# Building a routing table with one segmented scan and group-wide comparisons

### What is the reference?

```python
def _L0_ffn_ref(h, gate_w, gate_b, W1, b1, W2, b2):   # E = 8, K = 2, CAP = 640
    probs = jax.nn.softmax(x @ gate_w.T + gate_b, axis=-1)
    topk_prob, topk_idx = jax.lax.top_k(probs, K)
    for c in range(K):
        idx, prb = topk_idx[:, c], topk_prob[:, c]
        oh = jax.nn.one_hot(idx, E, dtype=jnp.int32)
        pos = jnp.take_along_axis(jnp.cumsum(oh, axis=0) - 1, idx[:, None], axis=1)[:, 0]
        keep = pos < CAP
        buf_idx = jnp.where(keep, idx * CAP + pos, n_slots)
        xbuf = jnp.zeros((n_slots, Dm), x.dtype).at[buf_idx].set(x, mode='drop')
        hmid = jax.nn.relu(jnp.einsum('ecd,edf->ecf', xbuf.reshape(E, CAP, Dm), W1) + b1[:, None, :])
        yb = jnp.einsum('ecf,efd->ecd', hmid, W2) + b2[:, None, :]
        y = y + ytok * (prb * keep.astype(prb.dtype))[:, None]      # ytok: yb gathered by buf_idx
x = x + 0.5 * _L0_ffn_ref(_layernorm(x), ...)
x = x + _L0_attn_ref(_layernorm(x), ...)
x = x + 0.5 * _L0_ffn_ref(_layernorm(x), ...)
```

### Which lines change?

- `choose` keeps the rank number of the chosen expert (`sel`), and `route` compares it with the ranks to make `oh`, now with tiles innermost.
- 16 scans of 32 columns over a copy of the counts become one scan of 512 columns read from PSUM, with a factor of 0 at the first tile of each expert. `upper` holds -1 under the diagonal instead of 1 above it, so that one operation gives the place.
- The caps, bases and row counts are worked out on GpSimd.
- In each group one VectorE operation makes `inlow` (1,024 columns) and one makes `hot` (640 columns, now bf16); GpSimd's subtraction and ScalarE's Abs and Relu are gone. ScalarE writes both pieces of `inblock`: four activations of 160 columns scaled by the tile number, and one of 640 columns scaled by the partition number.
- A third piece of the table, 80 columns wide, sums `hot` of the second choices alone; `pick` is read from it.

```diff
...
-    lg, pr, w1, red, oh, top = B["lg"][:, ts, :], B["pr"][:, ts, :], B["w1"][:, ts, :], B["red"][:, :, ts], B["oh"][:, :, ts, :], B["top"][:, :, ts]
+    lg, pr, w1, red, sel, top = B["lg"][:, ts, :], B["pr"][:, ts, :], B["w1"][:, ts, :], B["red"][:, :, ts], C["sel"][:, :, ts], C["top"][:, :, ts]
...
-        link(V.tensor_reduce(red[:, 2, :], w1, AX.X, ALU.max))
-        link(V.tensor_tensor(oh[:, c, :, :], w1, bc(red[:, 2, :]), ALU.is_equal))
+        link(V.tensor_reduce(sel[:, c, :], w1, AX.X, ALU.max))
         if c == 0:
-            link(V.scalar_tensor_tensor(pr, oh[:, 0, :, :], -2.0, pr, ALU.mult, ALU.add))
+            link(V.tensor_tensor(w1, w1, bc(sel[:, 0, :]), ALU.is_equal))
+            link(V.scalar_tensor_tensor(pr, w1, -2.0, pr, ALU.mult, ALU.add))
...
-            V.memset(zcol[:, :], 1.0)
+            link(V.memset(runs[:, :, :, :], 1.0))
+            V.memset(runs[:, :, :, 0], 0.0)
...
+            for c in range(TOPK):
+                last = V.tensor_tensor(oh[:, c, :, :], C["rank"][:, :].unsqueeze(2).to_broadcast([P, EXPERTS, TT]),
+                                       C["sel"][:, c, :].unsqueeze(1).to_broadcast([P, EXPERTS, TT]), ALU.is_equal)
+            link(last)
             V.tensor_copy(ohb[:, :, :, :], oh[:, :, :, :]).then_inc(ohb_ok, 1)
             V.tensor_scalar(halves[:, :, :].rearrange("p t c -> p c t"), top[:, :, :], 0.5, None, ALU.mult).then_inc(w_ok, 1)
             dve.wait_ge(cum_ok, 1)
-            f = lambda a: a[:, :, :, :].rearrange("p c t e -> p (c t e)")
-            link(V.tensor_copy(f(tot), PS[:, 1, :]))
-            for c in range(TOPK):
-                for e in range(EXPERTS):
-                    last = V.tensor_tensor_scan(inc[:, c, :, e], zcol[:, :], tot[:, c, :, e], 0.0, ALU.mult, ALU.add)
-            link(last)
-            link(V.tensor_tensor(f(pos), PS[:, 0, :], f(inc), ALU.add))
-            link(V.scalar_tensor_tensor(f(pos), f(pos), -1.0, f(tot), ALU.add, ALU.subtract))
+            f = lambda a: a[:, :, :, :].rearrange("p c e t -> p (c e t)")
+            V.tensor_tensor_scan(f(inc), f(runs), PS[:, 1, :], 0.0, ALU.mult, ALU.add).then_inc(summed, 1)
+            dve.wait_ge(summed, 1)
+            link(V.scalar_tensor_tensor(f(pos), PS[:, 0, :], -1.0, f(inc), ALU.add, ALU.add))
             link(V.scalar_tensor_tensor(f(oh), f(pos), float(CAP), f(oh), ALU.is_lt, ALU.mult))
-            link(V.tensor_scalar(kept[:, :, :], inc[:, :, TT - 1, :], float(CAP), None, ALU.min))
-            link(V.tensor_tensor(kept[:, 0, :], kept[:, 0, :], kept[:, 1, :], ALU.add))
-            V.tensor_copy(R["rows"][:, :], kept[:, 0, :])
-            link(V.tensor_scalar(base[:, 0, :], C["region"][:, :], -float(DROPPED), None, ALU.add))
-            link(V.tensor_scalar(base[:, 1, :], inc[:, 0, TT - 1, :], float(CAP), -float(DROPPED), ALU.min, ALU.add))
-            link(V.tensor_tensor(base[:, 1, :], base[:, 1, :], C["region"][:, :], ALU.add))
-            for c in range(TOPK):
-                link(V.tensor_tensor(w1[:, :, :], pos[:, c, :, :],
-                                     base[:, c, :].unsqueeze(1).to_broadcast([P, TT, EXPERTS]), ALU.add))
-                link(V.tensor_tensor(w1[:, :, :], w1[:, :, :], oh[:, c, :, :], ALU.mult))
-                link(V.tensor_reduce(slot[:, c, :], w1[:, :, :], AX.X, ALU.add))
+            dve.wait_ge(base_ok, 4)
+            link(V.tensor_tensor(pos[:, :, :, :], pos[:, :, :, :], base[:, :, :].unsqueeze(3).to_broadcast([P, TOPK, EXPERTS, TT]), ALU.add))
+            link(V.tensor_tensor(f(pos), f(pos), f(oh), ALU.mult))
+            link(V.tensor_reduce(slot[:, :, :], pos[:, :, :, :].rearrange("p c e t -> p c t e"), AX.X, ALU.add))
             link(V.tensor_scalar(slot[:, :, :], slot[:, :, :], float(DROPPED), None, ALU.add))
             link(V.tensor_copy(slot_u[:, :, :], slot[:, :, :]))
             flat = lambda a: a[:, :, :].rearrange("p c t -> p (c t)")
             link(V.tensor_tensor(flat(low_u), flat(slot_u), masks[:, 0, :].bitcast(U32), ALU.bitwise_and))
+            V.tensor_copy(low_g[:, :, :].rearrange("p t c -> p c t"), low_u[:, :, :])
             link(V.tensor_copy(low[:, :, :], low_u[:, :, :]))
             link(V.tensor_tensor(high[:, :, :], slot[:, :, :], low[:, :, :], ALU.subtract))
-            link(V.tensor_scalar(high[:, :, :], high[:, :, :], 1.0 / P, None, ALU.mult))
-            dve.sem_inc(place_ok, 1)
+            link(V.tensor_scalar(high_g[:, :, :].rearrange("p t c -> p c t"), high[:, :, :], 1.0 / P, None, ALU.mult))
             dve.wait_ge(counted, 2)
             for i in range(TT // (NH * GT)):
                 for g in range(NH):
                     dve.wait_ge(hot_used, i * NH + (g + 1))
-                    for a in range(GT):
-                        for c in range(TOPK):
-                            t = bass.ds(i * (NH * GT) + (g * GT + a), 1)
-                            last = V.tensor_scalar(inlow[:, g, a, c, :], count_b[:, :], low[:, c, t], None, ALU.is_equal)
-                    dve.wait_ge(abs_ok, i * (2 * NH) + (2 * g + 2))
-                    for c in range(TOPK):
-                        no = tile_no[:, c, bass.ds(i * (NH * GT) + g * GT, GT)]
-                        last = V.tensor_tensor(inblock[:, g, c, :, 0, :], hot[:, g, c, :, :],
-                                               no.unsqueeze(2).to_broadcast([P, GT, BLOCKS]), ALU.mult)
-                    last.then_inc(hot_ok, 1)
+                    ts = slice(i * (NH * GT) + g * GT, i * (NH * GT) + (g + 1) * GT)
+                    V.tensor_tensor(inlow[:, g, :, :, :].rearrange("p a c l -> p (a c) l"),
+                                    count_b[:, :].unsqueeze(1).to_broadcast([P, GT * TOPK, P]),
+                                    low_g[:, ts, :].rearrange("p a c -> p (a c)").unsqueeze(2).to_broadcast([P, GT * TOPK, P]), ALU.is_equal)
+                    V.tensor_tensor(hot[:, g, :, :, :].rearrange("p a c s -> p (a c) s"),
+                                    count[:, 0:BLOCKS].unsqueeze(1).to_broadcast([P, GT * TOPK, BLOCKS]),
+                                    high_g[:, ts, :].rearrange("p a c -> p (a c)").unsqueeze(2).to_broadcast([P, GT * TOPK, BLOCKS]),
+                                    ALU.is_equal).then_inc(hot_ok, 1)
             dve.wait_ge(tab_ok, 1)
...
-            V.tensor_scalar(R["pick"][:, :, 0], tab[:, 1, :], float(TOKENS), None, ALU.is_lt)
-            link(V.tensor_scalar(R["pick"][:, :, 1], tab[:, 1, :], float(TOKENS), None, ALU.is_ge))
-            link(V.scalar_tensor_tensor(tab[:, 1, :], R["pick"][:, :, 1], -float(TOKENS), tab[:, 1, :], ALU.mult, ALU.add))
             link(V.tensor_copy(R["dest"][:, :], tab[:, 1, :]))
             both = masks[:, 1, 0:1].bitcast(U32).to_broadcast([P, BLOCKS])
             V.tensor_tensor(R["token"][:, :], R["dest"][:, :], both, ALU.bitwise_and)
+            V.tensor_copy(R["pick"][:, :, 1], PS[:, 2, 2 * BLOCKS:3 * BLOCKS])
+            V.tensor_scalar(R["pick"][:, :, 0], PS[:, 2, 2 * BLOCKS:3 * BLOCKS], -1.0, 1.0, ALU.mult, ALU.add)
...
-            gp.wait_ge(counted, 2)
-            gp.wait_ge(place_ok, 1)
-            for i in range(TT // (NH * GT)):
-                for g in range(NH):
-                    gp.wait_ge(hot_used, i * NH + (g + 1))
-                    for c in range(TOPK):
-                        t = bass.ds(i * (NH * GT) + g * GT, GT)
-                        last = G.tensor_tensor(hot[:, g, c, :, :], count[:, 0:BLOCKS].unsqueeze(1).to_broadcast([P, GT, BLOCKS]),
-                                               high[:, c, t].unsqueeze(2).to_broadcast([P, GT, BLOCKS]), ALU.subtract)
-                    last.then_inc(apart_ok, 1)
+            gp.wait_ge(summed, 1)
+            G.tensor_scalar(base[:, 0, :], C["region"][:, :], -float(DROPPED), None, ALU.add)
+            G.tensor_scalar(kept[:, :, :], inc[:, :, :, TT - 1], float(CAP), None, ALU.min).then_inc(base_ok, 1)
+            G.tensor_scalar(base[:, 1, :], inc[:, 0, :, TT - 1], float(CAP), -float(DROPPED), ALU.min, ALU.add).then_inc(base_ok, 1)
+            gp.wait_ge(base_ok, 2)
+            G.tensor_tensor(base[:, 1, :], base[:, 1, :], C["region"][:, :], ALU.add).then_inc(base_ok, 1)
+            G.tensor_tensor(kept[:, 0, :], kept[:, 0, :], kept[:, 1, :], ALU.add).then_inc(base_ok, 1)
+            gp.wait_ge(base_ok, 4)
+            G.tensor_copy(R["rows"][:, :], kept[:, 0, :])
         @block.scalar
         def _(act):
             for i in range(TT // (NH * GT)):
                 for g in range(NH):
-                    act.wait_ge(apart_ok, i * NH + (g + 1))
-                    one = hot[:, g, :, :, :].rearrange("p c a s -> p (c a) s")
-                    nc.scalar.activation(one, one, ACT.Abs).then_inc(abs_ok, 1)
-                    act.wait_ge(abs_ok, i * (2 * NH) + (2 * g + 1))
-                    nc.scalar.activation(one, one, ACT.Relu, scale=-1.0, bias=1.0).then_inc(abs_ok, 1)
-                    act.wait_ge(abs_ok, i * (2 * NH) + (2 * g + 2))
```

(59 more changed lines are left out.)

### Where does the old version spend its time?

The page is one execution under the profiler, slowest core; times in us unless marked ns, Lnnn a source line. Parts: engine busy times, 40 slices in busy tenths (PEclk is TensorE's granted clock), DMA queues, the critical chain, the costliest instruction groups (busy, mean ns, idle before and its releaser), DMA issues. The chain is left out here.

```text
span 1997.4 us, 31103 instructions
## 1 busy us (share of the span) xinstructions
PE 1666.9 (83%) x10794; PEld 1375.7 (69%) x10796; DVE 1641.7 (82%) x2899; ACT 981.8 (49%) x1609; POOL 1312.9 (66%) x823
## 2 busy tenths in 40 slices
PE   5279999996578698988889988998786299999996
PEld 5179999995245465656566565655664299999996
DVE  5857777666479999999999999999996777777675
ACT  2433333331266676776667667776642433333331
POOL 2247646547378888888888887888852447555455
PEclk8589999998779799899989999899897599999998
DMA  6344434343444444454444444454523634444331
GB/s 205 96 118 105 93 75 101 83 75 38 147 143 149 149 134 157 143 153 137 153 142 148 150 152 144 132 156 142 152 81 102 195 74 102 81 90 90 79 69 23
DMA packets 161098, 237.57 MB, mean 119 GB/s; under 512 B 29482, under 2 KB 85408, under 8 KB 160416
## 3 DMA queue, kind: packets, MB, share of 16 engines
q1 hardware_dynamic: 130208, 198.84, 31.8%
q0 software_dynamic: 30720, 36.53, 11.3%
HBM read 202.57 MB, written 38.34 MB: 121 GB/s over the span
## 5 line engine op out<-in xcount | busy, mean ns | idle before, releaser
L1531 POOL TENSOR_TENSOR m_dB<-m_DTU,m_BC 128x1024 f32<-128x1024 f32 x256 | 603.1, 2362 | 150.3 <-DVE m_HS L1627 77.4
L1627 DVE TENSOR_TENSOR_SCAN PS<-PS,m_ST,m_dB 128x512 f32<-128x512 f32 x448 | 553.3, 1273 | 26.3 <-POOL m_dB L1531 26.3
L1284 ACT ACTIVATE PS<-m_DT,m_A 128x512 f32<-128x512 f32 x512 | 332.1, 681 | 197.9 <-DVE m_ST L1643 197.6
L1259 PEld LDWEIGHTS PS<-keep_ident,m_G 128*128 128x128 f32 x2048 | 254.1, 150 | 154.8 <-issue 71.2
L1259 PE MATMUL PS<-keep_ident,m_G 128*128 128x128 f32 x2048 | 294.4, 290 | 56.7 <-POOL m_G L1520 37.0
L1634 DVE TENSOR_TENSOR m_G<-PS,m_BC 128x512 f32<-128x512 f32 x448 | 298.3, 673 | 0.0
L635 PE MATMUL PS<-e_xh,e_wh 128*128 128x256 f32 x1008 | 290.0, 288 | 0.0
L692 ACT ACTIVATE e_hh<-e_u 128x512 fp32r<-128x512 f32 x252 | 156.2, 633 | 271.0 <-DVE e_u L748 267.7
L635 PE MATMUL PS<-e_xl,e_wh 128*128 128x256 f32 x1008 | 284.2, 282 | 0.0
L635 PE MATMUL PS<-e_xh,e_wl 128*128 128x256 f32 x1008 | 284.1, 282 | 0.0
L653 PE MATMUL PS<-e_wh,e_hh 128*128 128x256 f32 x1008 | 281.5, 279 | 0.0
(11 more groups left out here) (246 smaller groups left out, 3033.6 us busy)
## 6 DMA issues: line engine op xcount, KB each, us to landing
m_BC<-bc_rows SPq DMA_DIRECT2D x512, 256.0 KB, 3.8
layer_raw<-w SPq DMA_DIRECT2D x64, 512.0 KB, 3.8
xrows<-r_xn SPq DMA_DIRECT2D x9, 512.0 KB, 4.6
keep_X<-x SPq DMA_DIRECT2D x4, 1024.0 KB, 9.6
sums<-keep_X SPq DMA_DIRECT2D x4, 1024.0 KB, 11.2
out<-keep_X SPq DMA_DIRECT2D x4, 1024.0 KB, 11.1
keep_X<-sums SPq DMA_DIRECT2D x3, 1024.0 KB, 13.4
e_xin<-xrows,e_gix POOLq DMA_INDIRECT x160, 3.2
```

The source lines that it names most:

```text
L1259: last = M(PS[:, B_Y + j, ts], G[:, n % NG, j, ts], C["ident"][:, :], is_transpose=True, start=False, stop=(s == DS - 1 and a == CTT - 1))
L1284: return nc.scalar.activation(out, in_, func, **kw)
L1531: G_.tensor_tensor(dB[:, s % 2, :, :], DTU[:, es, :], BC[:, s % NBC, 0:1, :].to_broadcast([P, 2, CT]), ALU.mult).then_inc(dB_ok, 1)
L1627: V.tensor_tensor_scan(HS[:, :] if on_pool(n, j) else state(n, j), state(n, j), dB[:, s % 2, j, :], ST[:, s, e:e + 1], ALU.mult, ALU.add). ...
```

### How long did it take before?

| | before |
|---|---|
| median of 3 runs | 2003.51 us (2001.9 to 2014.19) |
| the profiled execution, its own time | 1999.26 us |
| its span in the profile | 1997.4 us |
| mean granted TensorE clock | 0.913 of full speed |
| PE busy | 1666.9 us (83%) |
| DVE busy | 1641.7 us (82%) |
| ACT busy | 981.8 us (49%) |
| POOL busy | 1312.9 us (66%) |
| first `route`: first table operation on DVE to first operation of `experts` | 58.25 to 97.75 us |
| second `route`: first operation to first operation of `experts` | 1540.20 to 1581.76 us |

### Did it help?

New time over old: 0.9883, so faster.

| | before | changed |
|---|---|---|
| median | 2002.70 us (4 runs, 2001.02 to 2014.19) | 1983.61 us (4 runs, 1979.76 to 1994.02) |
| ratio | | 0.9883, 95% interval 0.9843 to 0.9923 |
| the profiled execution, its own time and span | 1999.26, 1997.4 us | 1994.02, 1992.2 us |
| PE, DVE busy | 1666.9, 1641.7 us | 1681.0, 1615.9 us |
| ACT, POOL busy | 981.8, 1312.9 us | 974.2, 1290.3 us |

The kernel is 19 us (1.2%) faster by its medians. (The prediction started from 2003.51 us, the median of the first three executions; a fourth makes it 2002.70.) The ratios given under the experiments are against 18 further executions of the kernel before, median 2006.8 us (1999.47 to 2018.28), and leave out two slow executions, at a lower clock, of 2568.64 us (the kernel before) and 2133.69 us (the front alone).

The account below looks back on a forecast made before the run. The prediction took one chain through VectorE to bound the two routing stretches. Savings of 3.2 us before the comparisons, 5.5 in the loop and 0.3 in the tail made 9 a route, 18 in all: 2003.5 - 18 = 1985.5 us, range 1979 to 1994.

Parts of the forecast that it names:

- the slow rate: Comparison loop: VectorE's comparisons beside GpSimd take 5.49 us for 1,024 columns; broadcasting both operands might keep that.
- That the routes lie on the path, once each, and what is saved there shortens the kernel: Both routing stretches: nearly everything waits for one VectorE chain, so savings shorten the kernel once per route; the rest stays.
- Before the comparisons, 3.2 us a route: Routing ahead of the loop: one scan, fewer operations and work moved to GpSimd, less added work, save about 3.2 us net.
- The scan: Before the comparisons: 16 scans of 2.10 us become one of 512 columns at 1.27 us, 0.8 saved.
- The longer memset of the second route: Before the comparisons: a cost, counted with one more 256-column comparison and a copy at 0.6 to 1.1 us.
- The comparison loop, 5.5 us saved: Loop of each route: from 26.5 us to 21, with eight groups at 2.2 us paced by ScalarE.
- the last matmuls and the fill: Comparison loop, beside its eight groups: 2.0 us to fill and 1.5 us for the last matmuls.
- VectorE at 2.0 us a group: Comparison loop: VectorE needs about 2.0 us for a group's 1,024 and 640 columns, by the slope between 256 and 512.
- The way to a slower kernel, VectorE kept at the stretched rate beside GpSimd: Comparison loop: a group takes 6.3 us, the loop 54, the kernel near 2051 us; over 1% slower had chance 0.04.
- The tail, 0.3 us: End of each route: the shorter tail saves 0.3 us.

Follow-up runs that it names:

- the front alone: The kernel before with only the part ahead of the comparison loop changed (choose, one scan, bases on GpSimd, layout); 2005.42 us, ratio 0.9977.

### Why was the prediction right, and where its sizes were off?

The main cause of the gain is that GpSimd no longer works beside VectorE while the table is built. Before, VectorE never waited in the comparison loop, but its 128-column comparisons were stretched by GpSimd's 16 subtractions, by 8.1 us of 26.5 in each route, 0.51 us for each subtraction. In the changed kernel with the eight small comparisons put back, but GpSimd still out of the loop, the loop took 19.3 and 20.0 us; when GpSimd's subtractions were added there into a buffer that nobody reads, it took 28.05 and 28.04. Merging the eight comparisons alone, in the kernel before, left the loop at 25.96 us; in the changed kernel the merge is worth 1.3 us.

The prediction did not name this cause. Its sum for the new loop used only durations without stretching, and so took for granted that the slow rate would go; it spoke of the slow rate only as a risk. The total is therefore right, but the cause of the main gain was implied and not argued, and its closeness to the median is in part luck: the sum was 4.9 us short of what the traces give, and executions of one kernel lie up to 19 us apart (1999.47 to 2018.28 for the kernel before). The result, 1.2% faster, also fell on the side that had the smaller chance (0.37, against 0.59 for within 1%).

- *That the routes lie on the path, once each, and what is saved there shortens the kernel:* right. They are 12.0 and 10.9 us shorter, 22.9 in all, by two traces of the changed kernel that agree within 0.01 us. The medians give 19 us, with an interval of about 15 to 31 that covers both. The rest of the span differs between executions by some us: the first expert layer with Mamba took 1442.5 us in the trace of before, 1447.1 and 1447.7 in the two of the changed kernel, 1448.8 in a kernel whose code for these stages is that of before, and 1442.7 in one whose code there is the changed one (the run with the added load). Both lengths occur with either code, so the 5 us are not the change's.
- *Before the comparisons, 3.2 us a route:* the first route gave 3.1 (20.20 to 17.07 us), the second 2.0 (12.50 to 10.50) and 0.2 in `choose`. The scan went as forecast, 1.22 us for 2.10. What was missed: the reduction over 512 columns, now across experts in steps of the tile count, took 1.01 us where 0.69 was assumed; and VectorE waited 0.32 us for GpSimd's bases. The longer memset of the second route, which the prediction had counted, took 0.48 us.
- *The comparison loop, 5.5 us saved:* this is the mis-sized term. It measured 8.6 us (26.5 to 17.95) in both routes. The prediction set ScalarE as the pace at 2.2 us a group, with 0.32 us for an activation of 160 columns; four of them, with nothing between them, took 1.01 us, so ScalarE needs 1.8 and VectorE sets the pace at 1.87 us. That is 2.6 us over eight groups. What is left beside the eight groups is 3.0 us, where 3.5 were set for the last matmuls and the fill. Against the loop before, the 8.6 us are the 8.1 of stretching and 0.5 of everything else: the groups are shorter, the wait for the last matmuls longer (2.91 us for 1.48).
- *VectorE at 2.0 us a group:* 1.87. The two comparisons took 1.22 and 0.82 us and overlap a little. By the Trainium skill (VectorE: DVE Perf Modes, section "The TRN2 errata — SBUF-src ops pay a fixed extra latency per instruction"), an fp32 tensor_tensor add takes (N+151)/0.96 ns, measured there at 512 and 2,048 columns. For 1,024 columns that makes, as an estimate, 1.22 us. The trace has 1.22 for this bf16 comparison too, so its 16-bit operands brought no faster rate; whether that is because one of them is one value repeated over 128 columns was not tested.
- *The way to a slower kernel, VectorE kept at the stretched rate beside GpSimd:* this path, priced at 5.49 us for a group's large comparison and 2051 us for the kernel, did not come; the comparison took 1.22. It needed both engines in the loop, and the change takes GpSimd out. The prediction asked whether broadcasting would keep the slow rate; it didn't ask what the slow rate came from. With the large comparison beside GpSimd, in the kernel before, it took 1.78 us instead of 1.21, and the two products behind it 1.93 instead of 0.88. So even there it was never 5.49: the price goes by GpSimd's operations, not by columns.
- *ScalarE's Abs and Relu:* the prediction gave no own term to them. In the kernel before VectorE waits for neither in the loop, so taking out the passes alone, with GpSimd left in, should bring nothing; that was not run. But they are not free once the stretching is gone: the three passes repeat every 2.26 us, slower than VectorE's 1.87. With 1.4 us until the first of them and 1.5 after the last product, a loop that only lost the stretching would take some 21 us (an estimate from these rows). So of the 8.6 us, GpSimd's part alone would be some 5.5, and the rest needs the two passes gone as well.
- *The tail, 0.3 us:* 2.49 to 2.17 us.

The sum of 18 us stands against 22.9 in the traces and 19 between the medians. The parts measured are 2 × 8.6 for the loop, 3.1 + 2.0 for the front and 2 × 0.3 for the tail; the step that was mis-sized is the loop, 5.5 us forecast for 8.6.

### What carries over to other kernels?

Where VectorE is the chain and GpSimd helps it, compare the durations of the same VectorE instruction with GpSimd busy and at rest before counting the help as free: here GpSimd's two subtractions a group relieved VectorE of about 0.7 us (the 640-column comparison that replaces them) and cost it about 1.0. Count the helper's operations for the price, not the main engine's: merging VectorE's instructions saved almost nothing while GpSimd's stayed. A busy engine that never waits can still be slowed, and no list of waits shows it. For a gain near 1%, cut the traces at the same events and compare the stretches; whole spans carried 12 us that belonged to no code.

### What did the runs show of the hardware?

**VectorE and GpSimd hold each other up, one operation at a time.** GpSimd's operation here has two 320-column fp32 operands in SBUF and repeats every 0.68 us. Each one that met a VectorE instruction added 0.51 to 0.52 us to VectorE's pitch, whatever the instruction: 128-column comparisons against a per-partition number (0.16 us to 0.68), products of two 320-column operands (0.40 to 0.92), comparisons of two 1,024-column operands (1.14 to 1.66). With 16 GpSimd operations that makes 8.2 us; the kernel before shows 8.1 and the run with the added load 8.0. By the Trainium skill (GPSIMD Engine Reference, section "8. Key points"), GpSimd shares its SBUF interfaces with VectorE and contends with instructions in a two-port mode or with two SBUF inputs. The runs agree for two SBUF inputs; the small comparisons have one, and no trace shows in which mode they ran. It can also be GpSimd that is held. In the kernel before and in the run with the added load:

```profile
76.26 0.48 DVE L321 TENSOR_TENSOR r_inblock<-r_hot,r_tile_no 128x320 bf16<-128x320 f32 x1
76.42 1.29 POOL L361 TENSOR_TENSOR r_hot<-r_count,r_high 128x320 f32<-128x320 f32 x1 [2.24 <-PE PS L441]
...
82.49 0.81 DVE L313 TENSOR_TENSOR r_hot<-r_count,r_high_g 128x640 bf16<-128x640 f32 x1
82.60 1.28 POOL L361 TENSOR_TENSOR r_spare<-r_count,r_high 128x320 f32<-128x320 f32 x1
```

Here VectorE had begun first; it kept its length, and GpSimd's operation took 1.28 to 1.29 us instead of 0.72. Where GpSimd had begun first, as in the first group of the kernel before (68.72 against 68.75), VectorE was held. That the first to begin goes first is read from such cases and not tested; one kind of case departs from it: the second product, at 76.66, also kept its 0.48 us although GpSimd's operation was by then under way.

**TensorE's weight loads came in two speeds at the start of an execution.** The logits' lines in the two traces of the changed kernel (engine, operation, count: ns least, median, most; first and last start us), first in the first trace:

```profile
L407 PEld LDWEIGHTS PS<-keep_gate,r_xnT x128: 333/333/337, 23.1 to 60.1; 128*128 128x128 f32 x128
```

and the same line in the second trace:

```profile
L407 PEld LDWEIGHTS PS<-keep_gate,r_xnT x128: 191/192/337, 23.4 to 48.0; 128*128 128x128 f32 x128
```

The loads are busy for 27.8 us in one and 15.6 in the other, and that is the 12 us of the span; the transposes ahead of them differ little (235 and 226 ns a load). In the second trace the first loads are slow as well (the most is 337), and then the rate changes; in the first trace it never does within these 37 us. The granted clock in the first trace's records reads 1.00 throughout, although the loads take 333 ns; in the trace of before, with the fast loads, it reads 0.86, 0.80 and 0.71 from 20 to 50 us. So the number cannot be trusted there. Later in the first trace it still reads 1.00 while most of the bf16 loads of the table go from 0.15 us to 0.10, at 87.3 us; and the last loads of the first table take 0.10 us with eight comparisons and 0.15 with the added load, at 1.00 in both, which is where the waits of 2.91 and 3.64 us come from. Five of the seven traces of this study have the slow loads to the end of the stretch, among them one of a kernel whose code there is that of before. Their durations suggest that the array stays at the lower of its two clock levels, though the ratio is 1.74 and not 2 and no record shows it; why it leaves that level in some executions and not in others was not settled.
